# Layer norm, router, scatter, bias and shared expert of a two-layer graph network, merged into fewer stages

## What was changed

The three stages norm, router and scatter of layer 0 become one stage, `routed_front_stage`; router, shared expert and scatter of layer 1 become one, `routed_shared_stage`. The instructions are the same but for these: `comb0` is no longer stored to DRAM and read back (the bias matmuls read `combT` in SBUF), the two memsets of `carry` and `start` move, and the row buffer `s1_node` of layer 1 holds two tiles in place of ten, so ACT waits for the sends of tile t - 2 before it overwrites them. On DVE the plain one-hots (`hot`) now come before the gates, so the counts can be asked for earlier. Both new stages end with a GpSimd drain, as the scatter stages did. In the new functions `turn(t)` is the two times three transposes of tile t, `copy(t)` the two copies.

```
-        norm_stage(k, "ln1")
-        router_stage(k, "r0", 8, a["L0_router_w"], a["L0_router_b"], True, comb0, NG0)
-        scatter_stage(k, "s0", rows, a["L0_expert_b"], comb0)
+        routed_front_stage(k, 8, NG0, a["L0_router_w"], a["L0_router_b"], a["L0_expert_b"], rows)
...
-        router_stage(k, "r1", 16, a["L1_gate_w"], None, False, None, NG1)
-        shared_expert_stage(k, a["L1_sw13"], a["L1_sw2"])
-        scatter_stage(k, "s1", rows)
+        routed_shared_stage(k, 16, NG1, a["L1_gate_w"], a["L1_sw13"], a["L1_sw2"], rows)
...
+def routed_front_stage(k, E, NG, rw_dram, rb_dram, eb_dram, rows_dram):
...
+    SCORES, COUNTS, TURN, COMB = 6, 7, 3, 0
+    RT = 3
+    FIRST, HALFWAY = 3, 7
...
+                def scores(t):
+                    pe.wait_ge(scaled, FC * ((NT * (t + 1) - 1) // CW + 1))
...
+                variances(1)
+                variances(2)
+                pe.wait_ge(w_in, 48)
+                for t in range(TILES):
+                    mm = scores(t)
+                mm.then_inc(done, 1)
+                for t in range(HALFWAY):
+                    turn(t)
+                pe.wait_ge(cum, 1)
...
+                pe.wait_ge(comb_done, 1)
...
+                for t in range(HALFWAY, TILES):
+                    turn(t)
+                pe.wait_ge(laid, 2)
+                pe.wait_ge(copied, 2 * TILES)
+                for o in range(FC):
...
+                pool.wait_ge(slots, 1)
                 for t in range(TILES):
+                    pool.wait_ge(copied, 2 * t + 2)
+                    for j in range(2):
+                        pool.indirect_dma_start(rows_dram, bass.IndirectOffsetOnAxis(ap=k.slot[:, j, t:t + 1], axis=0),
+                                                node[:, t, :], None).then_inc(sent, 16)
+                pool.wait_ge(sent, 16 * 2 * TILES)
...
-def shared_expert_stage(k, w13_dram, w2_dram):
+def routed_shared_stage(k, E, NG, rw_dram, w13_dram, w2_dram, rows_dram):
...
+    FIRST, SEND = CH, 5
...
+                def turn(t):
+                    for h in range(2):
+                        if t >= 1:
+                            pe.wait_ge(copied, 2 * t + h - 1)
...
+                for n in range(FIRST):
+                    product(n)
+                pe.wait_ge(rw_in, 16)
...
+                mm.then_inc(done, 1)
+                t = 0
+                for n in range(FIRST, NN):
+                    product(n)
+                    if n == FIRST + 1:
+                        pe.wait_ge(cum, 1)
...
+                    if n >= SEND:
+                        turn(t)
+                        t += 1
                 pe.wait_ge(w2_in, 32)
+                pe.wait_ge(h_out, NN)
                 for y in range(FC * CH):
...
+                    if t < TILES:
+                        turn(t)
+                        t += 1
...
+                        if h == 0 and t >= RN:
+                            act.wait_ge(sent[t % RN], 32 * (t // RN))
...
+                for n in range(NN):
+                    if n == FIRST:
+                        choose()
+                    if n == FIRST + 2:
+                        place()
+                    hidden(n)
```

More of the change, by code:

```diff
@@ new lines, in routed_front_stage @@
+    SCORES, COUNTS, TURN, COMB = 6, 7, 3, 0
+    RT = 3
+    FIRST, HALFWAY = 3, 7
+    mean, cen, sq, var, eps, root, rec, scaled = (k.sem(f"ln1_{x}") for x in (
+        "mean", "centred", "squared", "var", "eps", "root", "inverse", "scaled"))
+    w_in, done, order, ex, comb_done, comb_turned, laid, cum, counted, consts, slots, neg = (k.sem(f"r0_{x}") for x in (
+        "in", "scores", "order", "exp", "comb", "comb_turned", "laid", "one_hot", "counted", "consts", "slots", "neg"))
+    turned, copied, sent = k.sem("s0_turned"), k.sem("s0_copied"), k.soft_sem("s0_sent")
@@ L1025, in _ @@
                 ch.then(nc.vector.tensor_tensor(pr[:, :, 1], tmp[:, 1, :], tmp[:, 3, :], ALU.mult))
[L1026 to L1032, removed]
+                ch.then(nc.vector.tensor_reduce(tmp[:, 4, :], pr[:], AX_X, ALU.add))
@@ L1033, in _ @@
+                ch.then(nc.vector.tensor_scalar(tmp[:, 4, :], tmp[:, 4, :], 1e-9, None, ALU.add))
+                ch.then(nc.vector.reciprocal(tmp[:, 5, :], tmp[:, 4, :]))
+                for j in range(2):
+                    ch.step(nc.vector.tensor_tensor(pr[:, :, j], pr[:, :, j], tmp[:, 5, :], ALU.mult))
+                ch.wait()
+                ch.step(nc.vector.tensor_copy(k.weight[:], pr[:]))
                 for t in range(TILES):
                     for j in range(2):
[L1035 to L1037 removed]
@@ L1143, in combine_stage @@
+                nc.vector.tensor_copy(k.slot[:], row[:]).then_inc(slots, 1)
+                for o in range(FC):
+                    dve.wait_ge(bias_done, o + 1)
+                    g = 3 * (o % 2)
+                    xo = k.xT[:, o, :].rearrange("p (c n) -> p c n", c=CH)
+                    nc.vector.tensor_tensor(xo, xo, ps[:, g:g + CH, 0:CW], ALU.add).then_inc(out, 1)
 def combine_stage(k, name, rows_dram, out_dram=None):
@@ L2802, in _ @@
                     tile_low(t)
-def shared_expert_stage(k, w13_dram, w2_dram):
+def routed_shared_stage(k, E, NG, rw_dram, w13_dram, w2_dram, rows_dram):
     nc, ps = k.nc, k.ps
     G = 4
+    NN = CH * G
+    SCORES, COUNTS, TURN = 4, 5, 6
+    RN = 2
+    FIRST, SEND = CH, 5
     high, split, w_high, w_split, h_done, sig, u1, h_out, y_done, y_out, w2_in = (k.sem(f"sh_{n}") for n in (
         "high", "split", "w_high", "w_split", "h_done", "sig", "u1", "h_out", "y_done", "y_out", "w2_in"))
+    rw_in, done, order, ex, b0, cum, counted, consts, slots = (k.sem(f"r1_{n}") for n in (
+        "w_in", "scores", "order", "exp", "neg", "one_hot", "counted", "consts", "slots"))
+    turned, copied = k.sem("s1_turned"), k.sem("s1_copied")
+    sent = [k.soft_sem(f"s1_sent{h}") for h in range(RN)]
     w_in = [k.sem(f"sh_w_in{h}") for h in range(2)]
@@ L2864, in weights_high, with copy @@
                     nc.scalar.activation(whi[:, g % 2], w[:, g % 2], ACT.Copy).then_inc(w_high, 1)
+                def copy(t):
+                    for h in range(2):
+                        act.wait_ge(turned, 2 * t + h + 1)
+                        if h == 0 and t >= RN:
+                            act.wait_ge(sent[t % RN], 32 * (t // RN))
+                        nc.scalar.activation(node[:, t % RN, HALF * h:HALF * h + HALF], ps[0:NT, TURN + h, 0:HALF],
+                                             ACT.Copy).then_inc(copied, 1)
                 for f in range(FC):
@@ L2875, in _ @@
                         weights_high(n // CH + 2)
+                    if n >= SEND:
+                        copy(t)
+                        t += 1
+                while t < TILES:
+                    copy(t)
+                    t += 1
+            @block.gpsimd
+            def _(pool):
+                nc.gpsimd.memset(before[:], 0.0).then_inc(consts, 1)
+                pool.wait_ge(consts, 1)
+                nc.gpsimd.affine_select(out=before[:], in_=before[:], compare_op=ALU.is_ge, fill=1.0, base=0,
+                                        pattern=[[-1, NT]], channel_multiplier=1).then_inc(consts, 1)
+                pool.wait_ge(consts, 2)
+                nc.gpsimd.iota(thr[:], [[P, TILES]], base=0, channel_multiplier=0,
+                               allow_small_or_imprecise_dtypes=True).then_inc(consts, 1)
+                pool.wait_ge(consts, 3)
+                nc.gpsimd.iota(bidx[:], [[1, NG]], base=0, channel_multiplier=0,
+                               allow_small_or_imprecise_dtypes=True).then_inc(consts, 1)
+                pool.wait_ge(slots, 1)
+                for t in range(TILES):
+                    pool.wait_ge(copied, 2 * t + 2)
+                    for j in range(2):
+                        pool.indirect_dma_start(rows_dram, bass.IndirectOffsetOnAxis(ap=k.slot[:, j, t:t + 1], axis=0),
+                                                node[:, t % RN, :], None).then_inc(sent[t % RN], 16)
+                for h in range(RN):
+                    pool.wait_ge(sent[h], 32 * (TILES // RN))
             @block.vector
             def _(dve):
+                ch = Chain(dve, order)
                 def weights_low(g):
```

439 lines of the change are left out of this document (271 added, 168 removed).

## The program it belongs to

```
x = x + gnn0(norm(x)) + attention0(norm(x))
x = x + moe0(norm(x))        # 8 experts, router bias, renormalised weights, expert bias
x = x + gnn1(norm(x)) + attention1(norm(x))
x = x + moe1(norm(x))        # 16 experts; and a shared expert of width 512:
                             # silu(x @ sw1.T) * (x @ sw3.T) @ sw2.T
```

## Where the time went without the edit

| | |
|---|---|
| median of 3 runs | 3147.97 us (3137.21 to 3149.17) |
| the profiled execution, its own time | 3143.14 us |
| its span from the first to the last instruction | 3141.3 us |
| PE busy, share of the span | 84% |
| DVE, ACT, POOL busy | 52%, 28%, 8% |
| DMA, mean over the span | 110 GB/s |
| granted TensorE clock, mean | 0.900 of 2.4 GHz |

### Its profile

How to read it: one execution, slowest core, us unless ns; L and a number is a source line. 1 busy time by engine, 2 the same in 40 slices (tenths; PEclk the granted TensorE clock), 3 DMA queues, 4 the chain that set the end, 5 groups by cost and what they waited for, 6 DMA issues and landing times. The chain is left out here.

```text
span 3141.3 us, 32212 instructions
## 1 busy us (share of the span) xinstructions
PE 2653.1 (84%) x11643; PEld 2027.9 (65%) x11643; DVE 1639.6 (52%) x2470; ACT 881.9 (28%) x1208; POOL 258.6 (8%) x251
## 2 busy tenths in 40 slices
PE   4996988989569957999899969999796895993994
PEld 3995554588459937956587745555695454863883
DVE  4348885632538754133327258887313735314995
ACT  3100012021137713201222234442212301213882
POOL 0000000000030030000000023332000400002003
PEclk9999998999669968978899989999897896996996
DMA  5300004320079932100113251200523000108996
GB/s 154 142 21 9 8 20 139 111 110 1 2 258 420 378 104 86 32 14 14 70 62 110 74 133 55 66 33 30 149 66 80 1 0 4 58 14 296 418 418 222
DMA packets 118537, 344.00 MB, mean 110 GB/s; under 512 B 43556, under 2 KB 55741, under 8 KB 109621
## 3 DMA queue, kind: packets, MB, share of 16 engines
q1 hardware_dynamic: 82100, 266.75, 23.9%
q10 hardware_dynamic: 18400, 44.85, 3.8%
q0 software_dynamic: 17920, 30.81, 3.7%
HBM read 257.82 MB, written 84.47 MB: 109 GB/s over the span
## 5 line engine op out<-in xcount | busy, mean ns | idle before, releaser
L2288 PE MATMUL ps<-g_p,g_h 125*128 125x418 f32 x960 | 341.3, 516 | 25.5 <-DVE g_p L2386 25.5
L2288 PEld LDWEIGHTS ps<-g_p,g_h 125*128 125x128 f32 x960 | 182.6, 190 | 182.0 <-issue 182.0
L1205 PE MATMUL ps<-e_wh,e_xh 128*128 128x384 f32 (+1 forms) x456 | 168.3, 369 | 0.4 <-DVE e_wl L1363 0.4
L1205 PE MATMUL ps<-e_wh,e_xl 128*128 128x384 f32 (+1 forms) x456 | 163.6, 359 | 0.0
L1205 PE MATMUL ps<-e_wl,e_xh 128*128 128x384 f32 (+1 forms) x456 | 163.5, 359 | 0.0
L1567 DVE TENSOR_TENSOR e_wl<-e_w,e_wh 128x1536 fp32r<-128x1536 f32 x84 | 145.1, 1753 | 11.9 <-ACT e_wh L1516 11.7
L2525 PE MATMUL ps<-g_p,normed 125*128 125x418 f32 x360 | 130.2, 523 | 17.4 <-DVE g_p L2638 17.4
L1363 DVE TENSOR_TENSOR e_wl<-e_w,e_wh 128x2304 fp32r<-128x2304 f32 x48 | 122.6, 2559 | 35.5 <-ACT e_wh L1327 35.4
L2379 DVE SCALAR_TENSOR_TENSOR ps<-g_rows,g_logits,normed 125x418 f32<-125x418 f32 x120 | 127.5, 1071 | 22.3 <-ACT normed L2309 10.5
L1205 PE MATMUL ps<-w_hi,h_hi 128*125 128x384 f32 (+1 forms) x320 | 110.3, 345 | 25.9 <-DVE w_lo L2797 15.7
L558 PE MATMUL ps<-hot_src,hot_dst 125*125 125x418 f16 x588 | 125.6, 368 | 3.7 <-DVE hot_dst L502 3.6
(11 more groups left out here) (453 smaller groups left out, 5841.7 us busy)
## 6 DMA issues: line engine op xcount, KB each, us to landing
e_w<-in_L_experts SPq DMA_DIRECT2D x84, 768.0 KB, 10.3
e_w<-in_L_experts SPq DMA_DIRECT2D x48, 1152.0 KB, 9.9
e_x<-expert_rows SPq DMA_DIRECT2D x52, 384.0 KB, 11.1
expert_rows<-e_y ACTq DMA_DIRECT2D x52, 384.0 KB, 7.0
expert_rows<-la_zeros ACTq DMA_DIRECT2D x9, 1536.0 KB, 14.1
wa_w<-in_L_W SPq DMA_DIRECT2D x16, 768.0 KB, 4.5
h<-normed SPq DMA_DIRECT2D x48, 209.0 KB, 1.9
h_tile<-h SPq DMA_DIRECT2D x10, 1000.0 KB, 5.5
```

The source lines that it names most:

```text
L1205: mm = nc.tensor.matmul(out, lhs[a], rhs[b], start=(start and m == 0), stop=(stop and m == 2))
L2288: mm = nc.tensor.matmul(ps[:, f, 0:CW], h_sb[:, i % 2, t, P * f:P * f + P], pr[:, n % 2, t, :], start=(t == 0), stop=(t == TILES - 1))
```

## Expected

PE, DVE and POOL were taken to bound the kernel in turns. Gains of 20.8 us (layer 0) and 58.9 (layer 1), 79.7 together, off 3143.14 or 3147.97 gave 3063.4 or 3068.3; forecast 3066, range 3044 to 3086.

## Timing with the edit

New time over old: 0.9724, so faster.

The changed kernel takes 3057.61 us (median of 4 runs, 3055.36 to 3064.91), the kernel before 3146.39 (4 runs beside them): a ratio of 0.9724, 95% interval 0.9707 to 0.9741, which is 87 us by the ratio; timed a second time beside other kernels it came to 0.9733 (0.9717 to 0.9749), 84 us. The forecast was 3066. The profiled execution has 3058.1 us of its own, a span of 3055.8 against 3141.3, and a mean granted clock of 0.912 against 0.900.

The account below looks back on a forecast made before the run.

Parts of the forecast that it names:

- Layer 0's chain: Layer 0: scores, DVE's router and POOL's first send all come earlier, so the next stage starts 20.8 us sooner.
- Bias and the trips of `comb0` at nothing: Layer 0: SP's two trips cost nothing; 24.27 us of bias matmuls hide beside POOL's sends, up to 24 us if uncovered.
- Layer 1: Merged router, shared expert and scatter: the stage behind them starts at 2804.0 against 2862.93, 58.9 us gained.
- cold start: Layer 1: the product after the scores starts at low clock, which rises 5.2 us later; 2.6 us lost.
- the 2.3 us before the fall: Layer 1's scores: 2.3 us at full speed, the rest at half clock, 23.0 us in all.
- the ring: Rival, layer 1: the two-tile row buffer makes PE wait for landings, 15 us in all, 3081 us; chance 0.12.
- All four terms: Layer 1: scores 23.0 us, cold product 2.6, counts and six turns 4.9, twelfth sigmoid to last add's end 56.2.
- Does DVE hold PE?: Layer 1: no; `choose` (8.6 us) and `place` (11.9 at most) are covered by 13.8 and 16 us of PE work.
- the clock that holds through the scores: Rival: full clock through the scores, gaining 10.3 + 2.6 us in layer 1 and 6.9 in layer 0; 3046 us, chance 0.15.
- the rule weighed there: Skill's rule for PE: kept busy without gaps, it reaches full clock; by it the time would be 3046 us.
- The slow rival: Rival, layer 1: low clock stays on through later products and y groups, 109 us more, 3175 us; chance 0.05.
- the last one: Rival: DVE's chain comes so late that PE and POOL wait as before, 65 to 95 us given back; chance 0.02.

Follow-up runs that it names:

- Half rows: Changed kernel with layer 0's twenty transfers sending only 384 of each row's 768 values; first send to next stage 35.22 us, against 47.10 in the changed kernel.
- l1_sends_late: Changed kernel with layer 1's ten turns and sends begun at the second product's first group; block start to next stage 200.22 us, against 180.86.
- the wide run: Changed kernel, layer 1's scores four tiles ahead of products, six singly behind halves; layer 0's scores with 8 columns held, 418 nodes streaming: 3046.14 us, 0.9665.

## Afterwards

### Why the prediction was right

The mechanism and the size both held: 79.7 us forecast, 84 to 87 measured, with the time in the range. By dates the merged stages gave 81.6 of it (19.6 in layer 0 for 20.8 forecast, 62.0 in layer 1 for 58.9), and timed alone 79.9; the rest is within what unchanged code varies from run to run. By its steps:

- *Layer 0's chain* (scores, router, first send): 20.8 forecast, 21.10 measured. Scores that end at 824.39 are 822.3 on the date line of before, since this norm began 2.11 us later (forecast 822.2); DVE's router took 844.50 - 824.44 = 20.06 us (20.3). Moving the plain one-hots ahead of the gates did take the wait of 2.92 away.
- *Bias and the trips of `comb0` at nothing*: right, by the run without the bias. The cover named was right too, but its owner wrong: I read 45.58 us as "most of it POOL's issue". Half rows show that it is the DMA engines that hold the end; POOL merely starts them. The number survived since 7.70 MB are the same before and after, and that is luck as far as the reasoning goes: a change of the pitch, or of the bytes, would have been priced wrongly. The stretch itself took 47.10 us and not 45.58, within what it varies.
- *Layer 1*: 58.9 forecast, 62.04 measured. The scores took 22.7 us (23.0), the product after them 8.70, so 1.8 of cold start (2.6, since the clock came back 3.7 us after products resumed and not 5.2). That the scores agree to 0.3 us is in part luck: the 2.3 us before the fall came from one stretch of other matmuls, and other profiles of the same code have the fall up to 5.7 us in, and the scores some 3 us shorter. The other eight products, the counts and six turns took 59.43 us, 4.4 over 8 x 6.876 (4.9). The twelfth sigmoid came at 125.09 (127.27); from there to the end of the last add 55.49 (56.2), so the ring cost next to nothing there. All four terms were sized a little high, and the third sigmoid came 0.6 us earlier than forecast.
- *Does DVE hold PE?* No: the sigmoids stay 6.8 to 7.6 us apart through `choose` and `place`.
- *What remained*, 2.5 to 6.4 us of unchanged code, is what such stretches vary from run to run.

Of the rivals, the clock that holds through the scores fell (0.50 for 18.6 us without a gap). With it fell, for these matmuls of 16 columns, the rule weighed there from the Trainium skill, "TensorE: Matmul & The Clock Gate", section "Why this matters for your kernels". Time near what this rival pointed at was there, but not by its mechanism alone: with the scores placed otherwise, layer 1 gave up 15 us, some of it clock and some idle time. The ring fell for this place of the turns and is real in the other, 19.4 us slower (200.22 - 180.86). The slow rival did not come: the clock was back at 1.00 by 2657, and nothing in the profile speaks for the last one.

### What to carry to other kernels

When engines take turns as the bound, lay one engine's chain beside another's long stage, and price the merge by the longest chain left, stage by stage, not by mean shares. Work in which the granted clock fell, here the scores of 16 columns, did best in time in which the engine waited anyway, and otherwise one tile at a time between wide matmuls. Before a gain of a few us is read from one profile, see how much the same code varies in others. A steady pitch of issue does not make the issuer the bound: look whether transfers still land long after the last one was issued.

### What was not expected of the hardware

- A busy PE was not enough for the full clock here. It fell to 0.50 in gapless rows of 16-column scores (22.7 us), and in those of the bias matmuls that contract 8 rows (0.50 from 847.75 to 865.40 in the changed kernel); it stood at 1.00 in matmuls with 8 held columns and 418 streaming over 128 rows (814.8 to 819.2 in the wide run). The fall in the scores came 2.5 to 5.7 us after their start, in six profiles of the same row of scores.
- The clock rose during transposes. Right behind layer 0's scores there are only transposes on PE, and it goes from 0.50 to 1.00 in 3 us:

```profile
824.20:826.20 2.00, 2.00 (x10) 2.00 (x11) 1.70 (x19) 0.78 (x2) 0.00 (x0) 0.50 0.00 0
826.20:828.20 2.00, 2.00 (x15) 1.92 (x14) 2.00 (x23) 1.70 (x5) 0.00 (x0) 0.77 0.03 8
828.20:830.20 2.00, 0.90 (x8) 0.70 (x6) 1.93 (x15) 1.97 (x5) 0.00 (x0) 1.00 0.02 4
```

  The Trainium skill, in "TensorE: Matmul & The Clock Gate", section "Part 4: PE-mode transpose", says that the full clock does not engage for transposes; these fp32 transposes show otherwise.
- In layer 1 the second send takes 1.95 us where others take 1.19, in ten profiles, each time beside a 1.75 us subtraction on DVE with two SBUF inputs. Where no such subtraction runs beside it, in the kernel before and in l1_sends_late, it takes 1.20 and 1.19 us. In the changed kernel:

```profile
2682.50 1.75 DVE L3039 TENSOR_TENSOR sh_w_lo<-sh_w,sh_w_hi 128x1536 fp32r<-128x1536 f32 x1
2683.37 1.95 POOL L3028 DMA_INDIRECT expert_rows<-s_node,slot  x1 [0.30 <-issue]
```

  That agrees with the Trainium skill, "SBUF — State Buffer", section "Who interferes with whom", by which GpSimd and VectorE share one pair of ports and one of them waits.
